# A maximum over partitions by a broadcast matmul, and another order of the key phase, in an adaLN block with kernel-feature attention and a LoRA FFN

### What does this kernel compute?

```python
mod = (silu(c) @ wmod).reshape(8, 6, 1, 256)
sa, ca, ga, sb, cb, gb = (mod[:, k] for k in range(6))
ga = (2 * (ga >= 0) - 1) * maximum(abs(ga), 0.25)      # gb alike
h = layernorm(x) * (1 + ca) + sa                       # x: 8 x 512 x 256
q, k, v = (proj(h, W) for W in (Wq, Wk, Wv))           # 16 heads of 64

def softmax_kernel(data, P, is_query):                 # P: 64 x 64
    dd = einsum('bhnd,md->bhnm', dn * data, P)
    diag = (sum(data * data, -1) * 0.5 * dn * dn)[..., None]
    mx = max(dd, axis=-1, keepdims=True) if is_query else max(dd)
    return ratio * (exp(dd - diag - mx) + EPS)

qp, kp = softmax_kernel(q, P, True), softmax_kernel(k, P, False)
D_inv = 1 / einsum('bhnm,bhm->bhn', qp, kp.sum(-2))
ctx = einsum('bhnm,bhne->bhme', kp, v)
x = x + ga * (merge(einsum('bhme,bhnm,bhn->bhne', ctx, qp, D_inv)) @ Wo + bo)
h = layernorm(x) * (1 + cb) + sb
x = x + gb * sum(value[e] * (relu(h @ wi.T + (h @ A_e.T) @ B_e.T) @ wo.T) for e in top2)
```

### What does the change do?

The maximum over partitions is no longer GpSimd's partition_all_reduce: TensorE multiplies the broadcast column of maxima by the identity, which puts all 128 of them in each row of a bank, and VectorE reduces the row. GpSimd takes x's low part behind the first low part of the keys, and the power of the layer norm ahead of the fourth. VectorE does statistics and normalization one unit earlier. x of batch 1 is loaded behind Wk, and wmod in two parts, the second behind Wq and wi. In the opening, the folds of P into Wk and the modulation swap places. The gates' matmuls of batch 0 go behind its units, and the LoRA parts and gate values from behind batch 0 into the last key batch. After the key phase ScalarE does all four exponentials of the last batch first, GpSimd their low parts, the features come two steps earlier, and VectorE copies one batch's contexts in place of ScalarE.

```diff
 sync
-            sp.dma_start(wmod_s, wmod.rearrange("(c p) n -> p c n", p=P)).then_inc(s_small, 16)
...
             sp.dma_start(wkT_f, wkT.rearrange("(a p) d -> p a d", p=P)).then_inc(s_wkT, 16)
+            sp.dma_start(wmod_s[:, :, 0:2 * D], ...).then_inc(s_wmod[0], 16)
             sp.dma_start(wk_f[:, :, :], wk.rearrange("(c p) n -> p c n", p=P)).then_inc(s_wk, 16)
+            sp.wait_ge(s_xhat, 1)
+            sp.dma_start(x_in[:, :, :], xv[1]).then_inc(s_x, 16)
             sp.dma_start(wq_f, wq.rearrange("(c p) n -> p c n", p=P)).then_inc(s_rest[0], 16)
             sp.dma_start(wi_f, wiT.rearrange("(c p) n -> p c n", p=P)).then_inc(s_rest[1], 16)
+            sp.dma_start(wmod_s[:, :, 2 * D:6 * D], ...).then_inc(s_wmod[1], 16)
...
 gpsimd
-            def batch_max(b):
-                pool.wait_ge(s_bm, b + 1)
-                pool.tensor_tensor(pool_pad[:, :], neg_half[:, 0:1], neg_half[:, 0:1], ALU.mult)
-                pool.partition_all_reduce(bmax_all[:, :], bmax[:, :], P, RMAX).then_inc(s_bma, 1)
             def keys(b, par, has_u, has_next):
                 if has_u:
-                    for q in range(TC):
-                        key_lower(b - 1, q)
+                    key_lower(b - 1, 0)
                     x_lower(b, par)
+                    key_lower(b - 1, 1)
+                    key_lower(b - 1, 2)
+                    if has_next:
+                        ln_power(b + 1)
+                    key_lower(b - 1, 3)
+                    if has_next:
+                        for c in range(DC):
+                            h_lower(b + 1, c, hT_of(b + 1))
...
+            for q in range(TC):
+                key_lower(LAST, q)
             iteration(0, wrap=False, late=False)
...
 tensor
             def features(u, par, k):
                 if k == 0:
-                    pe.wait_ge(s_kl, 4 * u + 4)
+                    pe.wait_ge(s_kh, 4 * u + 4)
                     pe.wait_ge(s_xl, u + 1)
...
-                for a in range(3):
+                for a in (0, 2, 1):
                     st, mv = PARTS[a]
+                    if k == 0 and mv == LO:
+                        pe.wait_ge(s_kl, 4 * u + 4)
...
+            def max_row(b):
+                pe.wait_ge(s_bm, b + 1)
+                pe.wait_ge(s_kss, 8 * (b + 1))
+                pe.matmul(bank[KS_BANKS[3]][:, 0:P], bmax[:, :].to_broadcast([P, P]), ident[:, :], start=True, stop=True).then_inc(s_mr, 1)
...
                     key_product(s, b, wkp_s, bank[KS_BANKS[s % 4]]).then_inc(s_kdd, 1)
...
-                    if not has_u and s == 5:
-                        mod_columns((6, 7, 8, 9), KF_BANK)
-                    if not has_u and s == 6:
-                        pe.wait_ge(p_modT, 2)
-                        gate_rows()
+                max_row(b)
+                if not has_u:
+                    pe.wait_ge(s_wmod[1], 16)
+                    pe.wait_ge(s_hh, 4 * (b + 1) + 4)
+                    mod_columns((6, 7, 8, 9), KM_BANK)
+                    gate_rows()
...
             def keys_rest(s):
-                if 2 <= s < 6:
-                    features(LAST, 1, s - 2)
-                if s == 4:
+                for k in {0: (0,), 1: (1, 2), 2: (3,)}.get(s, ()):
+                    features(LAST, 1, k)
+                if s == 3:
                     pe.wait_ge(s_krc, 2)
                     sums(LAST, 1, 5)
...
 scalar
             keys(LAST, True, False)
+            for q in range(TC):
+                key_exp(LAST, q)
+                if q == 0:
                     act.wait_ge(s_gm, 1)
                     act.activation(scale_all[:, :], mref[:, :], ACT.Exp, bias=gmax[:, :]).then_inc(s_sc, 1)
...
 vector
             def reference_max(u):
+                dve.wait_ge(s_mr, u + 1)
+                dve.tensor_reduce(bmax_all[:, :], bank[KS_BANKS[3]][:, 0:P], AX.X, ALU.max).then_inc(s_bma, 1)
                 dve.wait_ge(s_bma, u + 1)
...
                     key_unit(8 * b + s, s, b, has_u)
-                    if has_next and s == 3:
+                    if has_next and s == 2:
                         dve.wait_ge(s_x, 16 * (b + 2))
                         ln_stats(b + 1, x_in, modT[:, b + 1, 0:4])
-                    if has_next and s == 4:
+                    if has_next and s == 3:
                         dve.wait_ge(s_xl, b + 1)
                         ln_apply(b + 1, x_in)
+                    if not has_next and s == 1:
+                        lora_parts()
+                    if not has_next and s == 3:
+                        gate_values()
...
             keys(0, 0, False, True)
-            lora_parts()
-            gate_values()
```

More of the change, by code:

```diff
@@ L30 @@
 AX = mybir.AxisListType
-RMAX = bass.bass_isa.ReduceOp.max
 B, T, D = 8, 512, 256
@@ L137, in build @@
         bmax_all = sb("bmax_all", [P, 1])
-        pool_pad = sb("pool_pad", [P, 1])
         neg_ref = sb("neg_ref", [P, 1])
@@ L196, in build @@
         s_rest = [sem(f"{k}_loaded") for k in ("wq", "wi", "wo2", "lora")]
+        s_wmod = [sem(f"wmod_part{k}_loaded") for k in range(2)]
         s_pre = sem("features_loaded")
@@ L253, in build @@
         s_bm = sem("batch_max")
+        s_mr = sem("max_row_mm")
         s_bma = sem("batch_max_all")
@@ L356, in _ @@
             sp.dma_start(wkT_f, wkT.rearrange("(a p) d -> p a d", p=P)).then_inc(s_wkT, 16)
+            sp.dma_start(wmod_s[:, :, 0:2 * D], wmod.rearrange("(c p) n -> p c n", p=P)[:, :, 0:2 * D]).then_inc(s_wmod[0], 16)
             sp.dma_start(wk_f[:, :, :], wk.rearrange("(c p) n -> p c n", p=P)).then_inc(s_wk, 16)
+            sp.wait_ge(s_xhat, 1)
+            sp.dma_start(x_in[:, :, :], xv[1]).then_inc(s_x, 16)
             sp.dma_start(wq_f, wq.rearrange("(c p) n -> p c n", p=P)).then_inc(s_rest[0], 16)
             sp.dma_start(wi_f, wiT.rearrange("(c p) n -> p c n", p=P)).then_inc(s_rest[1], 16)
+            sp.dma_start(wmod_s[:, :, 2 * D:6 * D], wmod.rearrange("(c p) n -> p c n", p=P)[:, :, 2 * D:6 * D]).then_inc(s_wmod[1], 16)
             sp.wait_ge(w_lo, 2)
@@ L377, in _ @@
             sp.dma_start(bo_s[:, :], bo.rearrange("(a n) -> a n", a=1).to_broadcast([B, D])).then_inc(s_wv, 16)
-            with sp.Fori(1, B) as b:
+            with sp.Fori(2, B) as b:
                 sp.wait_ge(s_xhat, b)
@@ L467, in keys @@
                         lower(lo, src, hi).then_inc(w_lo, 1)
[L468 to L475, removed]
+                        if k >= 4:
+                            h_lower(b + 1, k - 4, hT_of(b + 1))
             ln_power(0)
@@ L536, in iteration @@
                         unit(i - back, u)
-                    for q in ({0: (0,), 1: (1, 2), 2: (3,)}.get(s, ()) if not wrap else ()):
-                        key_lower(LAST, q)
                     if wrap and s == 1:
                         x_plus_row(i, 1)
+            for q in range(TC):
+                key_lower(LAST, q)
             iteration(0, wrap=False, late=False)
@@ L599, in features @@
                     pe.wait_ge(s_fte, 4 * u + k)
-                for a in range(3):
+                for a in (0, 2, 1):
                     st, mv = PARTS[a]
+                    if k == 0 and mv == LO:
+                        pe.wait_ge(s_kl, 4 * u + 4)
                     for j in range(TC):
                         op = pe.matmul(bank[KF_BANK][:, :], xhat2[par][:, st, j, c * P:(c + 1) * P], kx[:, mv, j, T * half:T * (half + 1)],
-                                       start=(a == 0 and j == 0), stop=(a == 2 and j == TC - 1))
+                                       start=(a == 0 and j == 0), stop=(a == 1 and j == TC - 1))
                 op.then_inc(s_ft, 1)
@@ L633, in _ @@
             transpose_x(1, bank[7])
-            pe.wait_ge(p_dve, 3)
-            pe.wait_ge(s_small, 32)
             def mod_columns(chunks, to):
@@ L641, in mod_columns, with fold @@
                 op.then_inc(p_mod, 1)
[L643 to L646, removed]
+            def fold(half):
                 for c in range(DC):
@@ L651, in _ @@
                     op.then_inc(p_fold, 1)
+            pe.wait_ge(p_pf, 1)
+            pe.wait_ge(s_wkT, 16)
+            fold(0)
+            pe.wait_ge(p_dve, 3)
+            pe.wait_ge(s_wmod[0], 16)
+            mod_columns((0, 1, 2, 3), 5)
+            fold(1)
+            def max_row(b):
+                pe.wait_ge(s_bm, b + 1)
+                pe.wait_ge(s_kss, 8 * (b + 1))
+                pe.matmul(bank[KS_BANKS[3]][:, 0:P], bmax[:, :].to_broadcast([P, P]), ident[:, :], start=True, stop=True).then_inc(s_mr, 1)
             def gate_rows():
@@ L673, in keys @@
                         pe.wait_ge(p_modT, 1)
+                    if has_u and s == 3:
+                        pe.wait_ge(s_bma, b)
+                    if has_u and s == 4:
+                        pe.wait_ge(p_modT, 2)
+                        pe.wait_ge(p_gate, 1)
                     key_product(s, b, wkp_s, bank[KS_BANKS[s % 4]]).then_inc(s_kdd, 1)
@@ L694, in _ @@
             keys(0, 0, False, True)
```

(74 more changed lines are left out.)

### Where does the old version spend its time?

How to read it: one execution, slowest core, us unless ns; L and a number is a source line. 1 busy time by engine, 2 the same in 40 slices (tenths; PEclk the granted TensorE clock), 3 DMA queues, 4 the chain that set the end, 5 groups by cost and what they waited for, 6 DMA issues and landing times.

```text
span 1055.0 us, 18696 instructions
## 1 busy us (share of the span) xinstructions
PE 886.2 (84%) x6824; PEld 567.9 (54%) x6824; DVE 656.4 (62%) x1367; ACT 542.1 (51%) x877; POOL 487.5 (46%) x408
## 2 busy tenths in 40 slices
PE   4577988989988975987988988998988998998777
PEld 4233544545455452665566476475575575674544
DVE  3547355253543524578779769778777778787533
ACT  3444535354353435443865655845846747647422
POOL 3325234142341415435566475664664755755613
PEclk9798999999999986898999999999999999999899
DMA  6600000000000000010000000001001000001000
GB/s 240 183 2 20 2 21 1 20 20 0 20 0 0 1 1 1 1 36 32 1 2 31 27 0 30 25 0 41 14 2 52 0 30 25 0 30 25 1 25 21
DMA packets 11719, 25.83 MB, mean 24 GB/s; under 512 B 2050, under 2 KB 6154, under 8 KB 11682
## 3 DMA queue, kind: packets, MB, share of 16 engines
q1 hardware_dynamic: 11682, 25.34, 7.3%
HBM read 21.12 MB, written 4.22 MB: 24 GB/s over the span
## 4 chain that ended last, share of the span: by engine, by line
issue 25%; PE 24%; DVE 22%; POOL 14%; ACT 10%; DMA 1%; SPq 1%; POOLq 0%; DVEq 0%; ACTq 0%
POOL kexp L428 5%; PE bank L571 4%; PE bank L603 3%; POOL wkp_s L428 3%; PE bank L816 3%; POOL work L491 3%; PE bank L832 3%; DVE work L1404 2%; DVE stats L1152 2%; PE bank L625 2%; DVE qsum L1407 2%; PE bank L562 2%; PE bank L775 2%; ACT wkp_s L957 1%; POOL w L428 1%
## 5 line engine op out<-in xcount | busy, mean ns | idle before, releaser
L428 POOL TENSOR_TENSOR wkp_s<-sq_f,wkp_s 128x512 f16<-128x512 f32 x64 | 87.2, 1362 | 93.1 <-DVE wkp_s L1196 93.1
L428 POOL TENSOR_TENSOR w<-work,w 128x512 f16<-128x512 f32 x64 | 77.6, 1213 | 86.7 <-ACT w L1065 86.7
L1206 DVE TENSOR_REDUCE kdg<-sq_f 128x8 f32<-128x512 f32 x64 | 43.7, 683 | 109.3 <-ACT sq_f L966 109.1
L571 PE MATMUL bank<-wk_s,hT 128*128 128x512 f16 x384 | 96.6, 389 | 10.0 <-ACT sq_f L966 5.4
L603 PE MATMUL bank<-kexp,xhat 128*128 128x512 f16 x384 | 91.8, 390 | 11.0 <-POOL kexp L428 11.0
L562 PE MATMUL bank<-hT,wq_s 128*128 (+1 forms) x384 | 99.5, 398 | 0.0
L832 PE MATMUL bank<-featT,scores 128*128 128x256 f16 x768 | 87.7, 273 | 9.6 <-ACT scores L1069 8.9
L796 PE MATMUL bank<-xhat,wi_s 128*128 128x512 f16 x384 | 93.3, 379 | 2.4 <-DVE z_s L1513 1.4
L816 PE MATMUL bank<-wo_s,kexp 128*128 128x256 f16 x768 | 89.6, 275 | 5.9 <-DVE wk_s L1447 4.1
L571 PE MATMUL bank<-wkp_s,hT 128*128 128x512 f16 x384 | 94.5, 382 | 0.0
L428 POOL TENSOR_TENSOR kexp<-scores,kexp 128x1024 f16<-128x1024 f32 x32 | 68.0, 2142 | 52.1 <-issue 42.8
(11 more groups left out here) (166 smaller groups left out, 1844.4 us busy)
## 6 DMA issues: line engine op xcount, KB each, us to landing
x_in<-in_L_attn_x SPq DMA_DIRECT2D x16, 512.0 KB, 3.4
out_x<-xhat SPq DMA_DIRECT2D x8, 512.0 KB
row_a<-rows_scratch SPq DMA_DIRECT2D x8, 256.0 KB, 3.5
hT<-in_wmod SPq DMA_DIRECT2D x1, 1536.0 KB, 7.9
hT<-in_wk_t SPq DMA_DIRECT2D x1, 1024.0 KB, 9.2
featT<-in_L_attn_Wk SPq DMA_DIRECT2D x1, 1024.0 KB, 11.0
kexp<-in_L_attn_Wq SPq DMA_DIRECT2D x1, 1024.0 KB, 11.7
kexp<-in_wi_t SPq DMA_DIRECT2D x1, 1024.0 KB, 13.2
```

Of the source, the lines that this page charges most:

```text
L428: return pool.tensor_tensor(out, value, hi, ALU.subtract)
L571: op = pe.matmul(dst[:, :], hT[:, b, st, c, j * P:(j + 1) * P], w[:, mv, c, half * T:(half + 1) * T], start=(a == 0 and c == 0), stop=(a = ...
L1206: dve.tensor_reduce(kdg[s % 2][:, :], heads(sq_f[s % 2][:, :]), AX.X, ALU.add).then_inc(s_kdg, 1)
```

### How long did it take before?

| | kernel before |
|---|---|
| measured, median of 3 | 1054.25 us |
| profiled execution, its span | 1057.16 us, 1055.0 us |
| TensorE busy, share | 886.2 us, 84% |
| VectorE, ScalarE, GpSimd busy | 62%, 51%, 46% |
| mean granted TensorE clock | 0.954 |
| GpSimd's 8 reductions of the maximum | 73.9 to 380.3 us |
| TensorE busy, 120 to 160 us | 36.7 of 40 us |
| TensorE busy, 40 to 60 us | 9.9 of 20 us |
| TensorE busy, 400 to 440 us | 29.1 of 40 us |

### Did it help?

New time over old: 0.9481, so faster.

The changed kernel takes 999.67 us (median of 4 runs, 994.58 to 1003.25); the kernel before took 1053.43 us over the 4 runs beside it. The ratio is 0.9481, with a 95% interval of 0.9413 to 0.9549. The prediction was 999 us.

A forecast was written before the change was run, and what follows sets the result against it. TensorE was taken to set the key phase's pace, its long idle stretches being the possible gain. 26 + 2 (last key batch) + 12 + 5 + 2 + 8 = 55 us; 1054 - 55 = 999 us, 984 to 1018 in 8 of 10 cases.

The forecast's parts named there:

- The steady batches, 4.3 us each foreseen: Key-phase batch turns: TensorE's waits for batch sums and normalized x shrink, 4.3 us in each of six, 26 us.
- The 0.6 us a batch set aside: Key batches: an estimated loss of 0.6 us each for the new matmul and a low part queued behind the power.
- Batch 0, 17 us foreseen: Batch 0: 12 us from loading x of batch 1 early, about 5 from half-speed matmuls and earlier first weights.
- the 12 us: Batch 0: gain claimed from loading x of batch 1 early, ending TensorE's wait for it; 12 us.
- the idle of 12.3 us goes away: Batch 0: TensorE's 12.3 us idle, blamed on late x of batch 1, was to be won by loading it early.
- the 5 us: Batch 0: about 5 us claimed for the half-speed matmuls behind the gap and the earlier first weights together.
- The LoRA parts, 2 us foreseen: Batch 1: the LoRA parts leaving it were to gain 2 us.
- 6.3 were foreseen: Batch 1: the total gain foreseen for this stretch, 6.3 us.
- The end of the key phase, 8 us foreseen: After the key phase: exponentials and low parts first, so features wait less; 8 us of 31 back, an estimate.
- What was held against it: Late weights in batch 0, exponentials' 9 us stretching the end, key-phase clock a tenth lower: about 1070 us; no separate chance.

The follow-up runs named there:

- two others with the same batch 0: The changed kernel with the LoRA parts and gate values back between batches 0 and 1 (1005.8 us), and with the old end of the key phase (999.25 us).
- the one timed beside it: The changed kernel with the end of the key phase back in the old order; 999.25 us, ratio 0.9384.

### Why was the prediction right in its total and wrong in several of its terms?

**The main cause.** GpSimd's reduction over the partitions held TensorE up in every batch, and replacing it by a broadcast matmul and a VectorE reduction is what made the kernel faster. That matmul, put alone into the kernel before, gave 1032.0 us, a ratio of 0.978. The changed kernel with GpSimd's reduction put back took 1046.7 us, a ratio of 0.990, against 0.948 for the whole change. The two parts are not additive. From one maximum to the next it takes:

| | GpSimd's reduction | broadcast matmul |
|---|---|---|
| order of before | 43.8 us | 40.9 us |
| new order | 44.2 us | 38.2 us |

The new order (low parts of x and keys, statistics and normalization a unit earlier, the features' products with the keys' low parts last, and the LoRA parts moved out of batch 1, which alone are 7.1 us over the seven intervals, 1.0 each) gains 2.7 us a batch, but only without the reduction; with it, it gains nothing. There TensorE no longer waited for the normalized x, but 11.0 us in six batches for the keys' low parts in the features, and still 11.1 in five turns behind the batch sums. Which piece of the order brings how much of the other 1.7 us was not tried. In the key phase the reduction costs 2.9 us a batch in the old order and 6.0 in the new.

**How the reduction costs so much.** The instruction itself takes 0.38 us. Around it GpSimd is idle with nothing to wait for, 6.0 us ahead of it (156.6 to 162.6) and 7.1 us ahead of the subtraction that follows, as at the turn before:

```profile
119.25 0.38 POOL L453 PARTITION_ALL_REDUCE bmax_all<-bmax  x1 [6.22 <-issue]
...
121.19 1.06 ACT L976 ACTIVATE kexp<-scores 128x1024 f16<-128x1024 f32 x1
...
126.71 8.41 POOL L428 TENSOR_TENSOR kexp<-scores,kexp 128x1024 f16<-128x1024 f32 x4 [7.08 <-issue]
```

The Trainium skill, GPSIMD Engine Reference, section 2.1 Instruction dispatch, gives about 6 us for the first call of a freshly loaded GpSimd kernel, without an instruction that shows it; the gap here agrees in size, but that it is such a load was not tried, and no transfer for it shows: the instruction queues of the DMA carried 23 and 14 packets in the kernel before and 23 and 15 in the changed one, which has no reduction. The first gap made VectorE copy the sums late, and TensorE waited 2.5 us a batch in the context products, a wait that is gone with the matmul alone. The second made the keys' low parts start 4.5 us late (126.7 for an input that was ready at 122.2), and VectorE's units, statistics and normalization moved with them; but TensorE's wait for x then shrank from 12.7 us to 10.3 only, so most of that wait belonged to the old order.

**The steady batches, 4.3 us each foreseen.** The mechanism (TensorE's waits behind the batch sums and for the normalized x go away) was right and the size too low: batches 2 to 6 gained 29.3 us, 5.9 each. TensorE's two waits there, 25.0 us, are gone, and 0.9 us of a new one for the keys' last low part has come. The rows of these batches, before and after (in each the length in us, the busy time and count of TensorE, of its weight loads, of VectorE, ScalarE and GpSimd, then the granted clock, the DMA's share and GB/s), show the rest:

```profile
122.20:344.00 221.80, 196.79 (x1322) 108.41 (x1321) 100.34 (x225) 98.95 (x141) 72.33 (x50) 0.97 0.03 10
...
98.20:290.60 192.40, 191.07 (x1332) 104.08 (x1330) 105.54 (x230) 98.79 (x140) 70.55 (x40) 1.00 0.03 11
```

TensorE's idle time fell by 23.7 us, from 25.0 to 1.3, and its busy time by 5.7, while the granted clock rose from 0.97 to 1.00: this second term stood in no sum of the prediction. The 0.6 us a batch set aside for the new matmul and for a queued low part is what they took, 0.4 and 0.2 us. TensorE is now busy 99% of these batches, so a faster engine beside it would bring little more there.

**Batch 0, 17 us foreseen for an early x and a better opening.** This was the largest shortfall: 8.4 us came in the profiled execution, and about 5 and 6 in two others with the same batch 0 (batch 1 began at 60.0 us there and at 63.7 and 62.6 in those, 68.4 before). The profiled one had luck: its first unit ran at a granted clock of 1.00 and took 2.6 us, where those two took 5.1 at about half clock. The load itself helped: with x late again the transposes came at 54.0 us, against 41.7 in the profiled changed kernel and 44.5 and 45.5 in the two others, whose first units were as slow as this one's, and the kernel took 1009.6 us. That is about 9 of the 12 us. But the step "the idle of 12.3 us goes away" left out what VectorE would meet. The normalization now fell on GpSimd's four low parts of weights, run back to back, and took 8.0 us in place of 1.4, so TensorE still idled 8.0, and the six matmuls behind this idle still took 2.77 us as before, against 1.46 at full clock, so this part of the 5 us did not come either; the other did, as the first unit began at 20.5 us in place of 24.1. With these low parts made to wait for it, the normalization took 1.38 us, TensorE idled 1.4, six matmuls took 1.46 us, and batch 1 began at 53.3 us. That one collision ate 6.7 us against the profiled changed kernel and 9 to 10 against the two others; the kernel without it took 996.5 us, 2.7 less than the one timed beside it and within the spread of both, so its worth in the whole kernel is open. The other changes of the opening (the loads of wmod in two parts, the folds ahead of the modulation) were not tried alone.

**The LoRA parts, 2 us foreseen.** Mis-sized in the other direction. Back between batches 0 and 1 they make batch 1 46.1 us long in place of 38.2, so they were worth 7.9 us there, and the kernel took 1005.8 us. VectorE took up the first unit 7.0 us late; in batch 2 it has 6.1 us of idle time ahead of the statistics to catch up, so the delay reached TensorE, which waited 4.9 us in the features. In batch 7, where VectorE has no normalization to do, the same work was free: the batch took 37.0 us with it and without it. Batch 1 as a whole gained 15.6 us, where 6.3 were foreseen; the LoRA parts are half of it. The rest goes to the maximum and the new order; the matmul for the maximum alone brought 2.8 us of it (51.0 us for batch 1 in place of 53.8).

**The end of the key phase, 8 us foreseen.** Wrong: it gave nothing that can be measured. The features of the last batch do start earlier, 17.4 us behind the last maximum instead of 32.2. But with the old end put back into the changed kernel they start 25.3 us behind it, and the time was 999.25 us, a ratio of 0.938. At the first product with the attention contexts, step 7 of the first query iteration, both stand alike, 75 us behind the last maximum. The mistake was to take an earlier start of the features for an earlier end. With the old end TensorE waited 5.6 us for the keys' low parts in the features, with the new one not at all, and the iteration was no shorter. That the eight query steps, each a chain through ScalarE, VectorE and GpSimd, set its length, and that the features fill TensorE's gaps in it, is how I read the trace; no run shortened that chain. The 5.6 us between the two profiles behind the key phase are no sign of a gain, since kernels with the same new end took between 667.5 and 672.2 us from the last maximum to the last store.

**What was held against it.** None of it came: ScalarE began on the first of the late weights at 25.1 us in place of 29.2, the first query iteration did not grow (75.1 us from the last maximum to that product, 77.5 before), and the clock over the key batches rose.

**The sum.** That the forecast of 999 us met 999.67 us is luck, since errors cancelled: by the two profiles about 9 us too much for batch 0 and up to 8 for the end, about 9 too little for batch 1 and 8 for the later batches.

### What carries over to other kernels?

Ask of a GpSimd library reduction what it costs on either side, not how long its instruction is: a broadcast matmul against the identity and a short VectorE reduction gave the same number 5 us earlier and left GpSimd free. Before an instruction is moved, look at what runs on the neighbouring engine at its new place, and do not count an earlier start as a gain unless the thing it feeds was what ended the stretch. When two parts of a change lie on one chain, time each alone and both together: here the new order was worth nothing without the new maximum.

### What did the runs show of the hardware that was not expected?

Four VectorE tensor_scalar instructions of 128x256 float32 took 1.38 us in all with GpSimd idle, and 8.0 us while four GpSimd subtractions of 128x1024 ran back to back (8.5 us in all): up to 2.2 us for one, about as long as a GpSimd instruction of 2.1 us. The last three of them began at 35.15, 37.27 and 39.40 us, each 0.1 us behind a subtraction. In later batches, beside a single GpSimd subtraction, the same four took 2.55 us. The Trainium skill, SBUF — State Buffer, section Who interferes with whom, has VectorE's copies, casts and tensor_scalar in their two-port modes share an exclusively locked port pair with GpSimd; the trace agrees, as the last three of the four each take about as long as the GpSimd instruction that began just before.

GpSimd idled 5.6 to 6.3 us before each of its eight reductions and 42.8 us in six batches, up to 7.7 in one, before the subtraction that came next: in every batch and not only the first.

With the same work ahead of it and the same 3.8 us of idle, the first unit of batch 0 ran at a granted clock of 1.00 in one execution (2.6 us) and of 0.50 in others (5.1 us); what decides it no run shows.
